# Dense stage of a graph network: the node table's store goes first in SyncE's step, the normalised rows ahead of the second half's evictions

## The edit

In a step SyncE issues the store of tile i-1 ahead of both loads, where it came after them. ScalarE makes `h` of tile i+2 between `rectify_edges` of tile i+1 and the second half's evictions of tile i, where it came after these. No transfer and no instruction is added or taken away.

```diff
             def body(m, whole):
                 for s in range(2):
+                    stage(store, m, s - 1)
                     stage(load_x, m, s + 3)
                     stage(lambda turn, slot: load_ea(turn, slot, whole), m, s + 2)
-                    stage(store, m, s - 1)
...
                     stage(half(0), m, s)
                     stage(rectify_nodes, m, s + 1)
                     stage(rectify_edges, m, s + 1)
+                    stage(normalise, m, s + 2)
                     stage(half(1), m, s)
-                    stage(normalise, m, s + 2)
                     stage(root, m, s + 3)
```

## What the kernel has to compute

```python
h = jnp.maximum(_layernorm(x, axis=-1), 0.0)
# node_emb = _mlp(node_features, ...), edge_emb = _mlp(edge_features, ...)
def _mlp(x, w1, b1, w2, b2):
    return jnp.maximum(x @ w1 + b1, 0.0) @ w2 + b2
...
for l in range(ml_w1.shape[0]):
    h_s = node_emb[src]
    h_d = node_emb[dst]
    m_fwd = _mlp(jnp.concatenate([h_s, edge_emb, h_d], axis=-1), ml_w1[l], ml_b1[l], ml_w2[l], ml_b2[l])
    m_bwd = _mlp(jnp.concatenate([h_d, edge_emb, h_s], axis=-1), ml_w1[l], ml_b1[l], ml_w2[l], ml_b2[l])
    new_node_emb = node_emb.at[dst].add(m_fwd).at[src].add(m_bwd)
    node_emb = _mlp(new_node_emb, agg_w1, agg_b1, agg_w2, agg_b2)
```

## The kernel as it stood

| what | value |
|---|---|
| time, median of 3 | 5838.76 us (5829.12 to 5848.93) |
| profiled execution | 5835.23 us, span 5833.4 us, mean granted clock 0.86 |
| first and last square root of ScalarE in the dense stage (L573, x98) | 372.1 and 1821.9 us |
| busy over the span | PE 75%, PEld 58%, DVE 59%, ACT 38%, POOL 57% |
| idle of ScalarE in 500 to 1800 us before L602, ended by the store of `t_sb` | 306.0 us, 86 times |
| idle of TensorE there before L660, ended by `h` of L581 | 280.6 us, 87 times |

### Its profile

One profiled execution on the slowest core, in us unless ns is written; L12 is line 12 of the kernel. 1 busy time (PEld: TensorE's weight loads), 2 busy tenths in 40 slices (PEclk: granted clock), 3 DMA queues, 4 the chain that ended last, 5 costly groups with the idle time before them and its releaser, 6 DMA issues. The chain is left out here.

```text
span 5833.4 us, 148634 instructions
## 1 busy us (share of the span) xinstructions
PE 4358.3 (75%) x27793; PEld 3390.9 (58%) x27794; DVE 3436.6 (59%) x11598; ACT 2234.6 (38%) x6540; POOL 3343.1 (57%) x3447
## 2 busy tenths in 40 slices
PE   8437777678887999999999788888898200467666
PEld 2113333334444888888888788888888200355555
DVE  8925455557775666666655555555565788433333
ACT  0024344446664555555555444444444444000000
POOL 0014444446666777777777677777777100466666
PEclk9767788889998999999999999999999655555666
DMA  9963333335555888888777667776666677555555
GB/s 384 426 205 124 122 126 135 125 135 185 186 186 173 229 233 230 227 234 234 232 232 227 168 183 179 178 182 181 181 184 182 202 246 248 150 137 133 135 136 134
DMA packets 1120453, 1127.25 MB, mean 193 GB/s; under 512 B 201546, under 2 KB 994356, under 8 KB 1112074
## 3 DMA queue, kind: packets, MB, share of 16 engines
q1 hardware_dynamic: 883658, 757.42, 41.7%
q0 software_dynamic: 122112, 277.60, 18.5%
q10 hardware_dynamic: 114640, 91.77, 4.9%
HBM read 581.47 MB, written 545.84 MB: 193 GB/s over the span
## 5 line engine op out<-in xcount | busy, mean ns | idle before, releaser
L974 POOL DMA_INDIRECT l_nbr<-t,l_rec x2080 | 2025.1, 974 | 668.9 <-issue 577.4
L1359 POOL DMA_INDIRECT sp_nbr<-h_tab,sp_meta x560 | 530.1, 947 | 737.8 <-DMA sp_meta<-he 596.3
L823 POOL DMA_INDIRECT he<-rec_d,pos x392 | 392.9, 1002 | 952.2 <-ACT rec_s L626 858.7
L1420 PE MATMUL sp_ps<-sp_xh,ident 128*128 x1120 | 389.6, 447 | 688.0 <-DMA sp_nbr<-h_tab,sp_meta 575.4
L996 DVE TENSOR_TENSOR l_nbr<-l_nbr,l_rec 128x256 f32<-128x256 f32 x1040 | 440.3, 424 | 775.2 <-DMA l_nbr<-t,l_rec 774.3
L1060 PE MATMUL l_s_ps<-l_oh,l_msg 128*128 128x128 f32 x4160 | 663.2, 282 | 131.2 <-ACT l_msg L1116 128.0
L1420 PEld LDWEIGHTS sp_ps<-sp_xh,ident 128*128 128x128 f32 x1120 | 262.0, 290 | 795.5 <-issue 793.9
L1116 ACT ACTIVATE l_msg<-l_pre 128x256 f32<-128x256 f32 x1040 | 435.4, 419 | 708.4 <-DVE l_pre L1005 681.1
L1050 PE MATMUL l_pre_ps<-l_own,l_oht 128*128 128x128 f32 x4160 | 694.5, 290 | 4.0 <-DMA l_own<-t 4.0
L1060 PEld LDWEIGHTS l_s_ps<-l_oh,l_msg 128*128 128x128 f32 x4160 | 549.3, 192 | 175.1 <-ACT l_msg L1116 170.4
L1016 DVE SCALAR_TENSOR_TENSOR l_acc<-l_acc,pkeep,l_s_ps 128x256 f32<-128x256 f32 x1038 | 495.5, 477 | 128.9 <-PE l_s_ps L1062 95.2
(11 more groups left out here) (248 smaller groups left out, 8816.5 us busy)
## 6 DMA issues: line engine op xcount, KB each, us to landing
l_rec<-he SPq DMA_DIRECT2D x520, 264.0 KB
he<-wide SPq DMA_DIRECT2D x65, 2080.0 KB, 49.2
l_own<-t SPq DMA_DIRECT2D x1040, 128.0 KB
t<-l_res SPq DMA_DIRECT2D x520, 192.0 KB
t<-t_sb SPq DMA_DIRECT2D x98, 768.0 KB, 8.2
sp_xh<-xh_tab SPq DMA_DIRECT2D x71, 512.0 KB
out<-sp_acc ACTq DMA_DIRECT2D x544, 64.0 KB
l_nbr<-t,l_rec POOLq DMA_INDIRECT x2080
```

What stands on the lines that cost most here:

```text
L823: pool.indirect_dma_start(he[:, :], bass.IndirectOffsetOnAxis(ap=pos[s][:, to + t:to + t + 1], axis=0), rec[s][:, t, :], None).then_inc(ou ...
L974: pool.indirect_dma_start(nbr[:, c, :], None, t_in[0:NP, :].rearrange("r (a f) -> (r a) f", f=P), bass.IndirectOffsetOnAxis(ap=rec[:, c, m ...
L1359: pool.indirect_dma_start(nbr[:, j, :], None, h_tab[:, :], bass.IndirectOffsetOnAxis(ap=meta[:, j, 3:4].bitcast(I32), axis=0)).then_inc(nb ...
L1420: nc.tensor.matmul(bank(j), g["ident"][:, :], xh[:, bass.ds(slot, 1), :].rearrange("p a f -> p (a f)"), start=True, stop=False)
```

## Expected

The prediction took a loop through the node table's store to bound the early dense stage. 54 steps saving 243 us and 44 saving 44 us, together about 290 us, gave 5839 to about 5550 us, range 5480 to 5640 us.

## Timing with the edit

Run time went down by 6.3%.

The changed kernel takes 5464.99 us (median of 4 runs, 5463.75 to 5471.41) against 5837.86 us of the kernel before; the ratio is 0.9365, 95% interval 0.9351 to 0.9379.

What follows compares the result with a forecast made beforehand.

Steps and rivals of the forecast that it cites:

- Main cause: Dense stage, first 54 or so steps: store queued behind the 127-partition load sets the step; 17.5 to 13 us, saving 243 us.
- loop through the node table's store: Early dense steps: store landing, L602, normalised rows, loads, next store; 18.8 us apart, about 8 to 10 us after the change.
- Second part: Dense stage: TensorE gets its normalised rows earlier and then binds, at 10.5 us per step at full clock.
- The step that failed: Early dense steps: put at 13 us, not 10.5, as the edge load's 5 us and the scatters hold back VectorE's positions.
- the next bound: Dense stage without the store's loop: TensorE at 10.5 us per step, VectorE at 9.2 and GpSimd at 8.1 close behind.
- The small terms: Early steps from about 17.5 us; 44 late steps 12.0 to about 11.0, saving 44 us; later stages do the same work.
- The rival: Dense stage: store slow from DMA engine load; steps 0.4 us longer, 5880 us; chance of slower by over 0.3%: 0.02.

## Looking back

### Why the prediction came out on the right side and fell short

**Main cause, right.** The forecast was that the early 54 steps of the dense stage hang on a loop through the node table's store, and that the store is slow because it queues behind the edge load of 127 partitions. With the store issued first and nothing else changed the kernel took 5538.34 us, 292 us less than the 5830.70 us beside it. With both orders as they were and only the edge load cut to 112, 15 and 1 partitions it took 5540.74 us, 290 us less. Either way the early step falls from 17.24 to 11.8 or 11.9 us, and the store lands in 5.8 or 4.2 us instead of 9.4. Two different edits, which have in common that the store no longer follows close behind that load, give the same time. So the main cause of the measured outcome is that the store's landing, 9.4 us behind the 127-partition load, no longer sets the step.

**Second part, right in kind.** TensorE was to get its normalised rows early and not wait for them. With `h` made ahead of the second half's evictions and the store left behind the loads the kernel took 5665.62 us, 165 us less; its late steps, where the store was not slow, fell from 12.07 to 10.93 us. The two edits alone sum to 457 us, and together they gave 373, for both shorten the same loop: in the first 54 steps they save 290 us (store) and 120 us (rows) alone and 322 together. With the store already first, the rows' order is worth (0.9491 - 0.9365) x 5838 = 74 us by the ratios. In the late steps the store's place gave next to nothing: 11.97 us a step with it alone, and 11.18 with both orders, against 10.93 with the rows' order alone. Why both are not as fast there as the rows alone is open; it is one profile of each.

**The step that failed: 13 us for the early steps.** The prediction put them at 13 us in place of 10.5, because the edge load would still take its 5 us in the queue and hold back the scatters, and these VectorE's positions. They measured 11.27 us, so this one term, 54 x (13 - 11.27) = 93 us, is more than the whole miss of 85 us. The path was wrong as well as the size. VectorE did wait for scattered rows, 32.0 us in the 300 us from 500 to 800, but this did not reach TensorE: TensorE's idle time there is 25.9 us in all (300 - 274.08), and 25.8 us of it are direct waits for the edge load to land, 1.0 us a step. Nor did the steps get much shorter without that load: with it cut into 112, 15 and 1 partitions in the changed kernel, the early steps took 11.15 us, with the granted clock at 0.93 in place of 1.00, and the kernel's time did not fall (5474.80 us, ratio 0.9381, against 0.9365). The scatters are issued by GpSimd, and not in SyncE's queue as the prediction's wording has it; they share only the DMA engines with the edge load. I had added a cost to the next bound without following which engine it would stop, and for how long.

**The small terms.** The old early step was 17.24 us and not 17.5 (14 us less to save). The late steps came to 11.18 us where 11.0 were put, of 12.07 where 12.0 were put: 38 us saved, 44 forecast; TensorE's clock, which the prediction took as full, was 0.94 there (1100 to 1400 us). About 9 us came from outside the 97 steps, which the sum had at nothing. Together: 322 + 38 + 9 = 369 us in the profiled spans (5833.4 - 5464.0).

**The rival did not come.** The rival was that the store is slow from load on all DMA engines, so that the change would make the steps 0.4 us longer. In the kernel before with only its edge load cut the engines moved 188 GB/s in place of 122 and the store landed in 4.2 us.

**What bounds now.** No single wait does. The changed kernel's shortest steps, 10.3 us, are TensorE at full clock without a gap; GpSimd, with 8 scatters of about 1.0 us and 0.3 us of issue each, needs 10.4 to 10.6 us, so it would fall behind in those steps until a scatter lands late. That this is what keeps the mean at 11.2 is read from the trace below and is not shown: no run tested it.

### What to carry to other kernels

When a transfer is slow, look at what its queue was given just before it, and at how many partitions that had: 127 KB in a transfer of 127 partitions cost the 768 KB store behind it 5 us, and cutting it to 112 + 15 with the single row apart was as good as reordering the queue. When a loop is taken out of a stage, put the new step at the busiest engine's busy time plus only those waits that you can follow to that engine; VectorE's 32.0 us of waiting cost TensorE nothing here. And two edits that shorten one loop do not add up (292 and 165 us alone, 373 together).

### What was not expected of the hardware

**A faster TensorE lost its clock again and again.** With the store first alone, TensorE was idle 1.5 us in every step, and its clock was 1.00 from 500 to 800 and from 1200 to 1500 us. In the changed kernel it is busier, 290.50 of 300 us, and the clock of 1100 to 1400 us is 0.94. Windows of 10 us of the changed kernel; the columns are start:end, length, busy us of TensorE's matmuls, its weight loads, VectorE, ScalarE and GpSimd (instructions in brackets), clock, DMA share, GB/s:

```profile
1120.00:1130.00 10.00, 10.00 (x40) 5.54 (x39) 8.58 (x39) 6.94 (x19) 7.56 (x9) 1.00 0.63 208
1130.00:1140.00 10.00, 7.16 (x26) 3.47 (x24) 6.01 (x28) 3.90 (x11) 7.87 (x8) 0.89 0.68 224
1140.00:1150.00 10.00, 10.00 (x31) 5.31 (x30) 7.42 (x36) 4.70 (x13) 5.24 (x6) 0.60 0.57 184
1150.00:1160.00 10.00, 10.00 (x40) 5.45 (x39) 8.32 (x38) 7.12 (x19) 7.09 (x8) 1.00 0.36 129
```

The timeline of the changed kernel at that place shows what came before:

```profile
1124.95 1.12 PE L685 MATMUL re_ps<-eat,ee 64*128 64x512 f32 x2
...
1128.45 1.16 POOL L823 DMA_INDIRECT he<-rec_s,pos  x1 [0.30 <-issue]
...
1133.84 0.17 DVE L793 TENSOR_TENSOR pos<-posf,corr 128x8 int32<-128x8 f32 x1 [3.11 <-DMA he<-rec_s,pos]
...
1136.14 0.20 ACT L573 ACTIVATE std<-var 128x4 f32<-128x4 f32 x1 [5.64 <-DVE var L753]
...
1137.27 1.63 PE L678 MATMUL r_ps<-ht,ne 128*128 128x512 f32 x2 [2.84 <-ACT ht L589]
...
1138.82 2.07 PE L685 MATMUL re_ps<-eat,ee 64*128 64x512 f32 x2
```

The last scatter of a tile, issued at 1128.45, holds VectorE's positions until 1133.84; its variances and so ScalarE's root come late, ScalarE in its fixed order copies `ht` late, and TensorE stands for 2.84 us. Then the same two matmuls of L685 take 2.07 us where they took 1.12: the clock has gone from 2.4 to 1.2 GHz, and it is back in the window from 1150 us. The same happens near 1035, 1245 and 1340 us, behind idle stretches of 1.78, 3.11 and 3.35 us. But the length of such a stretch does not tell whether the clock falls: early in the same kernel TensorE stood for 2.85 us, and every 10 us window from 500 to 1000 us has a clock of 1.00. The rows are that early stretch, its window, and the shortest stretch that a drop followed:

```profile
504.00 0.60 PE L670 MATMUL eat_ps<-ident,ea 128*64 128x128 f32 x4 [2.85 <-DMA ea<-in_edge_attr]
500.00:510.00 10.00, 7.15 (x30) 3.91 (x28) 8.16 (x37) 4.81 (x13) 5.54 (x7) 1.00 0.59 197
...
1035.25 2.00 PE L678 MATMUL r_ps<-ht,ne 128*128 128x512 f32 x2 [1.78 <-ACT ht L589]
```

The Trainium skill (TensorE: Matmul & The Clock Gate, "What's actually happening") says that the clock is gated by how busy the engine has been lately; the trace agrees in that each of these four drops follows an idle stretch. At this place one late scatter cost TensorE 2.84 us of standing and then some 10 us of matmuls at half clock.

**SyncE's issue of a single row took long.** The load of one partition behind the one of 127 (L533) held SyncE for 3.10 us in the first row, of the kernel with the store first, and for 0.23 us behind loads of 112 and 15 partitions (the second row, of the kernel of before with its edge load cut):

```profile
704.47 3.10 SPq L533 DMA_DIRECT2D ea<-in_edge_attr  x1
```

```profile
703.66 0.23 SPq L534 DMA_DIRECT2D ea<-in_edge_attr  x1
```

Over 500 to 800 us the shortest, median and longest hold (in ns) were these in the kernel before, then in the changed kernel:

```profile
L533 SPq DMA_DIRECT2D ea<-in_edge_attr x16: 1007/1842/3268, 510.0 to 786.1; - x16
L533 SPq DMA_DIRECT2D ea<-in_edge_attr x27: 3342/3867/6461, 501.2 to 798.4; - x27
```

Whatever SyncE issues after such a load starts later; with the store last these 1.8 us were part of its loop, beside the later landing (9.4 us in place of 4.2).
